# A hybrid vision block on one core: each batch item taken apart through sampling and two attentions, and the query-key sums made as the bias of ScalarE's tanh

**Profiler page.** How to read it: one execution, slowest core, us unless ns; L and a number is a source line. 1 busy time by engine, 2 the same in 40 slices (tenths; PEclk the granted TensorE clock), 3 DMA queues, 4 the chain that set the end, 5 groups by cost and what they waited for, 6 DMA issues and landing times.

```text
span 209.8 us, 2834 instructions
## 1 busy us (share of the span) xinstructions
PE 159.5 (76%) x849; PEld 97.9 (47%) x854; DVE 154.8 (74%) x766; ACT 72.3 (34%) x126; POOL 58.4 (28%) x100
## 2 busy tenths in 40 slices
PE   7989698999898994877602931407388999999993
PEld 2368388999754841333301201306253576433431
DVE  1663889979726719996999999999888366856551
ACT  4483854000028239895300480201100341522210
POOL 8651100758860200001032524607613002000000
PEclk9988999999999858599965595755885899999998
DMA  6920000000000000000000000000000000000001
GB/s 200 424 103 3 0 0 2 0 3 0 0 8 0 0 0 3 0 0 3 2 0 2 0 0 2 0 0 2 0 0 0 0 3 2 0 0 0 3 0 50
DMA packets 1282, 4.26 MB, mean 20 GB/s; under 512 B 113, under 2 KB 881, under 8 KB 1010
## 3 DMA queue, kind: packets, MB, share of 16 engines
q1 hardware_dynamic: 1120, 3.90, 4.8%
q10 hardware_dynamic: 146, 0.17, 0.3%
HBM read 3.81 MB, written 0.26 MB: 19 GB/s over the span
## 4 chain that ended last, share of the span: by engine, by line
DVE 48%; PE 38%; POOL 4%; issue 3%; ACT 3%; DMA 2%; POOLq 0%; DVEq 0%
PE ps L1134 35%; DVE arena L732 7%; DVE simr L757 6%; DVE wprod L632 4%; DVE conv_sb L763 4%; DVE conv_sb L754 4%; DVE candr L776 3%; DVE arena L788 3%; POOL gn_sh L326 2%; DVE arena L616 2%; DVE arena L779 2%; DVE arena L773 2%; DMA x_sb<-x 2%; DVE bst L444 1%; PE ps L1144 1%
## 5 line engine op out<-in xcount | busy, mean ns | idle before, releaser
L341 POOL TENSOR_TENSOR rstd<-veps,neg_half 128x2 f32<-128x2 f32 x10 | 7.2, 718 | 70.6 <-DVE veps L449 70.6
L1134 PE MATMUL ps<-w_first,arena 128*50 128x128 f32 x48 | 10.8, 417 | 20.5 <-POOL arena L405 20.5
L1134 PE MATMUL ps<-arena,w_first 128*32 128x256 f32 (+1 forms) x200 | 20.8, 406 | 5.6 <-ACT arena L1048 5.6
L1134 PE MATMUL ps<-idle_work 128*128 128x512 bf16 (+1 forms) x63 | 21.8, 483 | 2.9 <-POOL idle_work L315 1.4
L349 POOL TENSOR_TENSOR wprod<-wprod 128x256 f32<-128x256 f32 x20 | 15.4, 790 | 18.9 <-DVE wprod L632 18.9
L1134 PEld LDWEIGHTS ps<-w_first,arena 128*50 128x50 f32 x48 | 9.4, 204 | 22.3 <-issue 12.4
L1134 PEld LDWEIGHTS ps<-arena,w_first 128*32 128x32 f32 (+1 forms) x200 | 13.5, 149 | 12.7 <-ACT arena L1048 7.0
L1134 PE MATMUL ps<-xlT,w_moe 128*128 128x512 f32 x36 | 18.7, 620 | 0.0
L732 DVE TENSOR_SCALAR arena<-qrep,kcol 128x256 f32<-128x256 f32 x56 | 15.1, 347 | 4.7 <-ACT kcol L1031 4.7
L632 DVE TENSOR_TENSOR wprod<-ps,win_w 128x640 f32<-128x640 f32 x20 | 15.5, 818 | 1.6 <-PE ps L1134 1.5
L1144 PE MATMUL ps<-w_first,xl 128*128 128x128 f32 x20 | 6.1, 390 | 11.6 <-DVE xl L455 11.6
(11 more groups left out here) (246 smaller groups left out, 327.3 us busy)
## 6 DMA issues: line engine op xcount, KB each, us to landing
w_moe<-pack_moe SPq DMA_DIRECT2D x1, 1728.0 KB, 10.0
w_peer<-pack_peer SPq DMA_DIRECT2D x1, 1057.5 KB, 6.4
w_conv<-pack_conv SPq DMA_DIRECT2D x1, 280.0 KB, 3.9
x_sb<-x SPq DMA_DIRECT2D x1, 256.0 KB, 3.5
out<-out_sb SPq DMA_DIRECT2D x1, 256.0 KB, 2.1
w_mid<-pack_mid SPq DMA_DIRECT2D x1, 232.0 KB, 4.3
w_first<-pack_first ACTq DMA_DIRECT2D x1, 167.0 KB, 3.3
rows<-row ACTq DMA_DIRECT2D x1, 2.8 KB
```

The costliest lines, as they stand in the source:

```text
L341: nc.gpsimd.tensor_tensor(rstd[:, tiles], veps[:, tiles], neg_half[:, tiles], ALU.pow).then_inc(s["ln_rstd"], 1)
L1134: return nc.tensor.matmul(out, lhsT, rhs, start=start, stop=stop)
```

**Starting point.**

| | before |
|---|---|
| time, median of 3 runs | 212.98 us (212.96 to 213.11) |
| the profiled execution: time, span | 211.53 us, 209.8 us |
| TensorE busy | 159.5 us (76%) |
| VectorE busy | 154.8 us (74%) |
| ScalarE busy | 72.3 us (34%) |
| GpSimd busy | 58.4 us (28%) |
| chain that ended last | DVE 48%, PE 38%, POOL 4%, issue 3%, ACT 3%, DMA 2% |
| of it: L732 (query-key sums), L757 (match-replace of the lists), L632 (image products) | 7%, 6%, 4% |
| mean granted TensorE clock | 0.859 |

**Reference program.**

```python
x = x + deformable_conv(group_norm(x))      # sampling: 16 groups, 9 points, offsets and masks from a depthwise conv
x = linear_attention(x)                     # Q, K through softplus
t = tokens(x)
t = t + additive_attention(ln(t))
t = t + peer_ffn(ln(t))                     # product keys: top 16 of 64, twice, then top 16 of the sums
t = t + nonlocal_attention(ln(t))
t = t + moe(ln(t))

def linear_attention(x):                    # per batch item
    Q, K, V = softplus(Wq x + bq), softplus(Wk x + bk), Wv x + bv
    KV = einsum('bmn,bcn->bmc', K, V)
    norm = 1 / einsum('bnm,bm->bn', Q, K.sum(-1) + 1e-6)
    return x + gamma * einsum('bnm,bmc,bn->bcn', Q, KV, norm)

def additive_attention(x):                  # per batch item, 256 x 256 pairs, 16 hidden units
    k, q = x @ Wx, x @ Wt
    h = tanh(q[:, :, None, :] + k[:, None, :, :] + bt)
    e = exp(einsum('bijq,qo->bij', h, Wa) + ba)
    return einsum('bij,bjd->bid', e / (sum(e) + 1e-7), x)
```

**Patch.** Every step from the sampling sum to the scores now takes a batch item as its argument. The first item is summed after five sampling steps and goes through the output product, the linear attention and the projections of the additive attention, while the second item's five sampling steps are put between those on VectorE and TensorE. Its tanhs run on ScalarE while the second item is sampled and projected; the second item's tanhs run during the selection of the first item's tiles. All 64 sums are the bias of a 256-column tanh, and `hsum` is gone. The copies of `k`, `v` and the tokens move from VectorE to ScalarE, those of the similarity weights from ScalarE to VectorE. ScalarE's function tables are loaded by written-out calls. Most `stay_busy` matmuls between sampling and the selection are gone, PSUM banks are given out anew, and several buffers share a new arena.

The tanhs on ScalarE:

```diff
-            for b in range(BUFFERS):
-                n = b * HB * REP // TOK
+            def tanhs(b):
+
+                n = b // NBUF
+                act.wait_ge(s["qrep_ready"], n + 1)
+                act.wait_ge(s["kcol_ready"], n + 1)
                 if b >= 2:
                     act.wait_ge(s["htan_used"], b - 1)
-
-                for j in range(ACT_ADDS[b]):
+                for j in range(HB):
                     g = b * HB // GT * GT + ORDER[b * HB % GT + j]
-                    nc.scalar.activation(htan[:, b % 2, j, :], qrep[:, n * TOK:(n + 1) * TOK], ACT.Tanh, bias=kcol[:, g:g + 1])
-                act.wait_ge(s["hsum_ready"], b + 1)
-                nc.scalar.activation(htan[:, b % 2, ACT_ADDS[b]:], hsum[:, b % 2, ACT_ADDS[b]:], ACT.Tanh).then_inc(s["htan_ready"], 1)
-                if b == 0:
-                    queries(1)
-                if b == TOK // REP // HB:
-                    scores_exp(0)
-            scores_exp(1)
+                    last = nc.scalar.activation(htan[:, b % 2, j, :], qrep[:, batchcols(n)], ACT.Tanh, bias=kcol[:, g:g + 1])
+                last.then_inc(s["htan_ready"], 1)
```

ScalarE's order:

```diff
+            sampled(0)
+            window_copy(3)
+            key_logs(0)
+            query_logs(0)
+            tokens_copied(0)
+            nc.scalar.preload_act_table_set("exp_and_others")
+            normed_copied(1, 0)
+            queries_and_keys(0)
+            tanhs(0)
+            sampled(1)
+            for b in range(1, NBUF):
+                tanhs(b)
+            nc.scalar.preload_act_table_set("natural_log_exp_and_others")
+            scores_exp(0)
+            key_logs(1)
+            query_logs(1)
+            tokens_copied(1)
+            nc.scalar.preload_act_table_set("exp_and_others")
...
             sim_copy(1)
...
+            normed_copied(1, 1)
+            queries_and_keys(1)
+            tanhs(4)
+            tanhs(5)
+            tanhs(6)
             exp_all(0)
-            sim_copy(3)
+            tanhs(7)
+            scores_exp(1)
             exp_all(1)
             exp_chosen(0)
             exp_unchosen(0)
+            exp_chosen(1)
+            normed_copied(2, 1)
+            sim_copy(2)
+            sim_copy(3)
+            exp_unchosen(1)
+            nc.scalar.preload_act_table_set("gelu_and_others")
+            act.wait_ge(s["ha_psum"], 1)
+            nc.scalar.activation(hgel[:], bank(0)[0:NC_, :], ACT.Gelu).then_inc(s["hgel_ready"], 1)
+            nc.scalar.preload_act_table_set("exp_and_others")
             exp_all(2)
-            exp_chosen(1)
-            exp_unchosen(1)
             exp_all(3)
```

VectorE's order (the sums of both items, the copies and the joint linear attention that stood here are removed):

```diff
+            weighted_images(2)
+            weighted_images(3)
+            weighted_images(4)
+            tap_product(3)
...
+            residual(0)
+            weighted_images(5)
+            key_softplus(0)
+            query_softplus(0)
+            weighted_images(6)
+            key_values(0)
+            weighted_images(7)
+            ticket = linear_attended(0)
+            weighted_images(8)
+            norm_apply(ticket, t_b[:], HALVES[0])
+            weighted_images(9)
...
+            residual(1)
...
+            ticket = attended(0)
+            key_softplus(1)
+            query_softplus(1)
             norm_apply(ticket, t_a[:], HALVES[0])
...
+            key_values(1)
+            linear_ticket = linear_attended(1)
...
-            lists(0)
-            ticket = attended(1)
-            lists(1, lambda: norm_apply(ticket, t_a[:], HALVES[1]))
+            lists(0, lambda: norm_apply(linear_ticket, t_b[:], HALVES[1]))
+            lists(1)
             largest_sums(0)
             strike(0)
-            lists(2)
             inverse_sum(0)
             largest_sums(1)
+            ticket = attended(1)
             strike(1)
+            norm_apply(ticket, t_a[:], HALVES[1])
+            inverse_sum(1)
+            lists(2)
             lists(3)
-            inverse_sum(1)
+            largest_sums(2)
             hidden(0)
-            largest_sums(2)
             strike(2)
```

TensorE's order:

```diff
+            residual_product(0)
+            window_sums(3)
+            projections(0)
+            pe.wait_ge(s["winw_ready"], TILES)
+            tokens(0)
+            key_sums(0)
+            images_again(7)
+            accumulate(5)
+            numerators(0)
+            images_again(8)
+            accumulate(6)
+            images_again(9)
+            accumulate(7)
+            transposed(1, 0, bank(KV_BANK[0]))
+            accumulate(8)
+            queries_and_keys(0)
+            accumulate(9)
...
+            residual_product(1)
...
+            similarity_weights(0)
+            scores(0)
+            projections(1)
+            tokens(1)
+            scores(1)
...
+            similarity_weights(1)
+            scores(2)
+            value_weights()
+            scores(3)
+            values(0)
+            key_sums(1)
+            transposed(2, 0, bank(KV_BANK[0]))
+            numerators(1)
...
+            similarities(0)
+            similarities(1)
+            transposed(1, 1, bank(KV_BANK[1]))
+            queries_and_keys(1)
+            for b in range(NBUF, BUFFERS):
+                scores(b)
             values(1)
-            similarities(1)
-            transposed(2, (4, 4), HALVES[1])
-            pe.wait_ge(s["xlT_ready"], 4)
+            transposed(2, 1, bank(KV_BANK[1]))
             similarities(2)
```

More of the change, by code:

```diff
@@ L341, in ln_pow, with window_adds @@
                 nc.gpsimd.tensor_tensor(rstd[:, tiles], veps[:, tiles], neg_half[:, tiles], ALU.pow).then_inc(s["ln_rstd"], 1)
[L343 to L349, removed]
+            def window_adds(b):
+                for i in range(b * TPB, (b + 1) * TPB):
+                    pool.wait_ge(s["wprod_ready"], i + 1)
+                    w = wprod[:, i % RING]
+                    nc.gpsimd.tensor_tensor(w[:, 0:2], w[:, 0:2], w[:, 2:4], ALU.add).then_inc(s["wsum_ready"], 1)
+            ln_pow(HALVES[0])
+            ln_pow(HALVES[1])
+            for b in range(0, 8):
+                window_adds(b)
+            ln_pow(HALVES[0])
+            for b in range(8, NBAT):
+                window_adds(b)
             link(nc.gpsimd.tensor_tensor(spread_sum[:], ident[0:PARTS * E, 0:E], ident[0:PARTS * E, E:2 * E], ALU.add))
@@ L409, in _ @@
             pair_sums(1)
[L410 to L419, removed]
+            chosen_less_largest(0)
+            probabilities(0)
+            chosen_less_largest(1)
+            ln_pow(HALVES[1])
+            probabilities(1)
+            pair_sums(2)
+            pair_sums(3)
+            chosen_less_largest(2)
+            probabilities(2)
+            t = TILES - 1
+            chosen_less_largest(t)
+            pool.wait_ge(s["cexp_ready"], t + 1)
+            pool.wait_ge(s["crec_ready"], t + 1)
+            normalised(cexp, cexp, t).then_inc(s["norm_last"], 1)
             for tiles in HALVES:
@@ L529, in far_all_shifts @@
                 nc.vector.memset(far_c, 0.0).then_inc(s["far_acc_ready"], 1)
[L530 to L533, removed]
+                dve.wait_ge(s["far_acc_psum"], n + 1)
+                nc.vector.tensor_copy(dcnT[:, batchcols(n)].rearrange("q (h a w) -> q a h w", a=2, w=WW),
+                                      bank(6 + n)[:, 0:TOK].rearrange("q (a h w) -> q a h w", a=2, w=WW))\
+                    .then_inc(s["far_done"], 1)
             dve.wait_ge(s["x_in"], 16)
@@ L657, in _, with residual, key_softplus @@
             tap_product(2)
+            def residual(n):
+                dve.wait_ge(s["x2_psum"], n + 1)
+                nc.vector.scalar_tensor_tensor(x2[:, batchcols(n)], bank(QN_BANK[n])[:, 0:TOK], wt("first", "out_b"), x_sb[:, n, :],
+                                               ALU.add, ALU.add).then_inc(s["x2_ready"], 1)
+            def key_softplus(n):
+                some = slice(n * TPB, (n + 1) * TPB)
+                dve.wait_ge(s["k_log"], n + 1)
+                nc.vector.tensor_tensor(k_sp[:, some], kr[:, some], ka[:, some], ALU.add).then_inc(s["k_sp_ready"], 1)
@@ new lines, in linear_attended @@
+            def linear_attended(n):
+                some = slice(n * TPB, (n + 1) * TPB)
+                dve.wait_ge(s["num_psum"], n + 1)
+                link(nc.vector.reciprocal(rden[:, some], num_psum(n)[:, :, C]))
+                link(nc.vector.tensor_scalar(rden[:, some], rden[:, some], wt("first", "gamma1"), None, ALU.mult))
+                dve.wait_ge(s["x2T_ready"], n + 1)
+                for a, t in enumerate(HALVES[n]):
+                    last = nc.vector.scalar_tensor_tensor(t_b[:, t, :], num_psum(n)[:, a, 0:C], rden[:, t:t + 1], t_a[:, t, :],
+                                                          ALU.mult, ALU.add)
+                link(last)
+                return norm_stats(t_b[:], 1e-5, HALVES[n])
@@ new lines, in attended @@
+            def attended(n):
+                some = slice(n * TPB, (n + 1) * TPB)
+                dve.wait_ge(s["v_psum"], n + 1)
```

(114 more changed lines are left out.)

349 lines of the change are left out of this document (157 added, 192 removed).

**Forecast.** The prediction took VectorE to bound the query-key and selection stages. A gain of 7 us before the first list and a loss of 7.8 us in the selection summed to +0.8 us: 213.8 us, range 209.5 to 217.0.

**Outcome.** The kernel now needs 5.4% more time.

| | before | changed |
|---|---|---|
| time, median | 213.05 us (212.96 to 213.84) | 225.09 us (223.70 to 225.25) |
| ratio to before | 1 | 1.0542, 95% interval 1.0494 to 1.0591 |
| the profiled execution: time, span | 211.53 us, 209.8 us | 225.25 us, 223.5 us |
| TensorE busy | 159.5 us (76%) | 166.3 us (74%) |
| VectorE busy | 154.8 us (74%) | 141.4 us (63%) |

What follows compares the result with a forecast made beforehand.

Steps and rivals of the forecast that it cites:

- the likelier side: Whole kernel: the change makes it slower, given a chance of 0.50, against 0.38 for faster and 0.12 for within 0.2%.
- a gain of 7 us in the first item's stage: Start to first list: the first MAX8 comes at about 91.5 us instead of 98.61.
- a loss of 7.8 us in the selection: Selection: 5.5 us idle VectorE at the first inverse sum, 2 us before the third list, 0.3 us smaller pieces.
- VectorE bounds the stretch: Query-key and selection stages: VectorE busy 17.79 of 19 and 55.38 of 58 us; 52 additions of 13.94 us leave it.
- The first tanh starts near 67 us: First item, after five of ten sampling steps: its first tanh starts near 67 us instead of 79.06.
- The first item's 32 tanhs take 13.7 us: First item's tanh stage on ScalarE: 32 biased tanhs take 13.7 us, priced from four taking 1.71 us.
- The rest of the chain to the first list takes 10.8 us: After the first item's tanhs: exponential, values, norm and similarities, with second item's softplus, bring the first MAX8 to about 91.5 us.
- 5.5 us of idle VectorE at the inverse sum, 2 us ahead of the third list: Selection: VectorE waits 5.5 us for exponentials behind second item's tanhs, then 2 us for norm, transposes, similarities and copies.
- From the third list on nothing changes: Selection from the third list to the kernel's end: no time gained or lost.
- The case for the other side: First item runs 3 us further ahead because logarithms and window sums overlap with sampling; time about 210.5 us; faster had 0.38.

**Why the prediction was wrong.**

The forecast was 213.8 us, in a range of 209.5 to 217.0; the measured time is 225.09 us, against 213.05 before. The direction of the likelier side was right and the size was not. The forecast was the sum of two steps, a gain of 7 us in the first item's stage and a loss of 7.8 us in the selection.

**Main cause.** Between them, two things make the changed kernel slower. TensorE carries both items' work in one in-order queue at 1.2 GHz while the first item's tanhs wait for it, and ScalarE carries the second item's tanhs while the selection waits for its exponentials. With 20 idle matmuls (their results are read by nobody) put into TensorE's gaps of the first item's stage, the kernel took 218.57 instead of 225.09 us. With 24 of the second item's 32 tanhs left out as well, it took 212.64 us, which is the time of the kernel before (ratio 1.0012, 0.9985 to 1.0038). That is 6.5 and 5.9 us, as much as the whole loss. The second of these is the price of work that the kernel needs. In the traces 5.7 us of the 5.9 lie behind the first MAX8s, where that edit acts. The two are not all: the low clock in the similarities costs some 3 us more (below), so by these sums other parts of the change give back about as much; that was not measured.

**"VectorE bounds the stretch", so taking its additions away helps: true before, worthless after.** VectorE was busy 17.79 of 19 us in the query-key stage of the kernel before, and lost its additions. In the changed kernel it has 1.18 us of work from 74 to 86 us: the bound had moved to TensorE. The engine that was relieved stood idle.

**"The first tanh starts near 67 us": 70.35 us.** The second item's sampling steps stand between the first item's pieces, and VectorE waits 2.5 us for the last window weights. Which piece the forecast priced too low was not separated, and the start varies: in the trace of a variant that is the same kernel up to there it was 69.20 us.

**"The first item's 32 tanhs take 13.7 us": 19.7 us. This is the step that failed, by the most.** ScalarE's own time was right: four buffers at 3.3 us are 13.2 us. The stage was treated as ScalarE's alone. The sum left out that ScalarE has two buffers and needs TensorE to read them, that TensorE had the second item's output product, the second item's projections and the similarity weights queued between, and that this work runs at half speed. In the trace TensorE is busy 12.00 of 12 us from 74 to 86 at a granted clock of 0.50, and ScalarE waits 3.70 and 2.67 us. With the 20 idle matmuls the clock was 1.00 in the same stretch, and the stage took 14.0 us (69.39 to 83.36).

The Trainium skill, in "TensorE: Matmul & The Clock Gate", section "Part 1: The HAM clock gate (the "warmup" mystery)", says that the throttled clock is the default and that activity releases it. The trace with the idle matmuls agrees (1.00 instead of 0.50 from 74 to 86 us), but the trace of the changed kernel does not: TensorE was busy for all 12 us of that stretch and the clock stayed at 0.50, and here the measurement decides. The change had taken away the idle matmuls that the kernel before has between sampling and selection. They had not kept that kernel's clock up throughout either: it was 0.50 from 83 to 89 us.

**"The rest of the chain to the first list takes 10.8 us": about 12.5 us**, from the last tanh's end at 90.07 to 102.55 (the end of the first MAX8s at 104.85 less their own 2.30 us). The forecast gave no prices for the parts of this piece. The eight similarity matmuls at 1.2 GHz are a part of it: with 28 idle matmuls ahead of the similarities of both items, besides the 20 of the first stage, the eight took 3.70 instead of 5.8 to 6.5 us and the kernel 215.25 instead of 218.57 us. Together with the steps above, the gain of 7 us became a loss of 4.0.

**"5.5 us of idle VectorE at the inverse sum, 2 us ahead of the third list": 4.5 and 3.9 us.** The mechanism was right. The first size was near: VectorE reached the first inverse sum 20.6 us after the first MAX8s, where the forecast had 20 (its own terms add up to 19.3), and ScalarE's input came after 25.1, where it had 25.5 without prices for the parts. ScalarE's queue runs the second item's tanhs ahead of the exponentials of the first item's tiles, and with 24 of these 32 tanhs left out, beside the 20 idle matmuls, the wait fell from 5.7 to 0.7 us. The second wait came out at nearly twice the forecast; with the idle matmuls ahead of the similarities it measured 2.3 us, so the low clock accounts for most of what was missing. The stretch lost 9.9 us in all, against 7.8 forecast: 8.4 us of waits and 1.6 us of work.

**"From the third list on nothing changes": right from the fourth list's end,** where the two kernels take 65.8 and 65.6 us.

**The two parts of the change apart.** With the items left together and only the sums moved to ScalarE's bias, the kernel took 222.37 us, 9.9 us above before. About 8 of these are the bias form itself: ScalarE's stretch of tanhs took 26.6 instead of 18.4 us, as eight biased 256-column tanhs take 3.3 us and one of 2048 columns 1.91. The Trainium skill, in "ScalarE: Activation LUTs", section "What ACT_TABLE_LOAD costs", gives about 280 ns and 0.833 ns per column for an ACTIVATE with a bias per partition. The estimate from it for 256 columns is 493 ns, and the trace agrees with a mean of 494 ns. Taking the items apart was to hide that, and the waits in the two stages cost as much as it hid and about 2.5 us more. The rival explanation, that in the changed kernel too the short tanhs are what the first stage pays for, is not borne out: with VectorE's additions back for three of its four buffers the tanhs ended 4.3 us earlier, the exponential behind them waited for TensorE until 92.8 us, and the kernel took 227.37 us. TensorE worked without a gap there, at a granted clock of 0.50. That holds for the low clock alone: with the clock up ScalarE was busy for 11.05 of 12 us, and whether VectorE's additions would pay then was not tried.

The case for the other side, "3 us further ahead and the time is about 210.5", did not come: the first item's tanhs began 3.3 us late. By the forecast's own sum it would have been 210.8 us.

What stays open: the share of the queue's order against that of its clock. Idle matmuls raise the clock without changing the order, and 0.6 us of ScalarE's waits were left, so order alone at full clock costs little in that stage; a better order at the low clock was not tried.

**What to carry to other kernels.**

When an engine is relieved by moving its work elsewhere, lay out the new stage for every engine that feeds it, in queue order and at the clock that TensorE will have there. With two buffers between producer and consumer, anything queued ahead of the consumer can hold up the producer once both are full. When work is interleaved to hide it, keep TensorE's filler matmuls until a trace shows that the interleaving fills the gaps; 20 of them put back gained 6.5 us here. And work that hides behind the selection hides only as long as nothing the selection needs stands behind it in the same queue.

**What the hardware showed beside this.**

The lower clock can outlast the gaps that it follows. In the changed kernel TensorE had gaps between 62 and 74 us (1.74 of 3 us busy from 62 to 65, 0.34 of 3 from 71 to 74). Then it was busy without a pause from 74 on, and the clock stood at 0.50 until about 87 us. In the traces of two variants with such gaps it was still there at 104 us. What decides when it rises was not found; the work in that stretch was small matmuls, many of them with 64 columns. Times can spread with it: with 24 of the second item's tanhs left out, the kernel ran from 219.17 us (mean clock 0.835) to 225.64 (0.802), and with the 20 idle matmuls added from 211.76 to 213.66. The changed kernel itself spread less, from 223.70 to 225.25.

Some of VectorE's operations took longer while GpSimd worked. Two `tensor_scalar` of the norm, 0.60 us elsewhere, took 1.45 us beside a GpSimd addition in the changed kernel:

```profile
64.78 1.41 POOL L354 TENSOR_TENSOR wprod<-wprod 128x256 f32<-128x256 f32 x2 [0.76 <-DVE wprod L645]
64.81 1.45 DVE L469 TENSOR_SCALAR xl<-t_b,mv,rstd 128x128 f32<-128x128 f32 x2
```

With VectorE's additions back for three of the first item's buffers, the first 16 of them took 6.66 us, from 69.3 to 75.9, while GpSimd was busy for 4.20 of the 6 us from 69 to 75; the next eight took 2.17 us, with GpSimd idle. That they stand side by side is seen; that one causes the other was not tested.
